# Feed-forward phase: router and gates moved within a step, gates turned in the router's bank, ScalarE's order changed

### What is the reference?

```python
def ffn(x):                                # x: 8 x 512 tokens, 128 wide
    logits = x @ router_w + router_b       # 8 experts
    gates = softmax over the 2 largest logits, zero for the others
    routed = sum over e of gates[e] * ((silu(x @ w1[e]) * (x @ w3[e])) @ w2[e])
    shared = sum over 2 shared experts of (silu(x @ w1) * (x @ w3)) @ w2
    return routed + shared
x = x + 0.5 * ffn(layernorm(x))
x = x + mamba(layernorm(x))
x = x + 0.5 * ffn(layernorm(x))
```

### Which lines change?

In a middle step TensorE's order becomes: up 0, turn of x (s+1), turn of the gates (s), down 2 (s-1), up 1, spread 1, router (s+1), down 3, up 2, spread 2, down 4, up 3, and from there as before. The turned gates go to the router's bank PS in place of PB, with a wait for the last gated product of step s-1 ahead of the first spread. VectorE's chain for the gates of s+1 is drawn together and ends ahead of product(4), and the low part of x goes ahead of the statistics. ScalarE copies the turned gates ahead of silu(1), and makes high part 1 ahead of silu(2). GpSimd does its power for the softmax ahead of low part 2.

```diff
--- before.py
+++ after.py
@@ -391,9 +391,9 @@
                 low_part(s, 1)
                 if last and next_norm:
                     next_norm.power(pool, 0, 0)
-                low_part(s, 2)
                 if not last:
                     routing.softmax_power(pool, s + 1)
+                low_part(s, 2)
                 if last and next_norm:
                     next_norm.power(pool, 1, 1)
                 low_part(s, 3)
@@ -404,7 +404,7 @@
             def gates_out(s, p):
 
                 act.wait_ge(gTp_ready, s + 1)
-                act.activation(gT[p][:, :], PB[:, :], ACT.Copy).then_inc(gT_ready, 1)
+                act.activation(gT[p][:, :], PS[:, :], ACT.Copy).then_inc(gT_ready, 1)
 
             def silu(s, p, c):
                 n, b = chunk(s, c), buf(p, c)
@@ -439,13 +439,17 @@
                 silu(s, p, 0)
                 if not last:
                     routing.x_high(act, s + 1, 1 - p, PT)
-                if not first:
+                if first:
+                    silu(s, p, 1)
+                    gates_out(s, p)
+                    high_part(s, 0)
+                else:
                     high_part(s - 1, 4)
-                silu(s, p, 1)
-                gates_out(s, p)
-                high_part(s, 0)
+                    gates_out(s, p)
+                    high_part(s, 0)
+                    silu(s, p, 1)
+                high_part(s, 1)
                 silu(s, p, 2)
-                high_part(s, 1)
                 if not first:
                     out_copy(s - 1)
                 silu(s, p, 3)
@@ -573,37 +577,37 @@
                     return
                 g = Gates(routing, dve, s + 1, 1 - p, PS)
                 product(s, p, 0)
+                routing.x_low(dve, s + 1, 1 - p, PT)
                 norm.stats(dve, s + 2)
-                routing.x_low(dve, s + 1, 1 - p, PT)
                 norm.moments(dve, s + 2, p)
                 product(s, p, 1)
                 norm.variance(dve, s + 2, p)
                 gated(s, p, 1)
                 g.logits()
-                product(s, p, 2)
                 g.largest(0)
                 g.equal(0)
                 g.order()
-                gated(s, p, 2)
                 g.first_of()
                 g.mark(0)
                 g.remove()
+                g.largest(1)
+                g.distance()
+                product(s, p, 2)
+                g.equal(1)
+                g.order()
+                g.first_of()
+                gated(s, p, 2)
+                g.mark(1)
                 product(s, p, 3)
-                g.largest(1)
                 if not first:
                     residual(s - 1)
-                g.equal(1)
-                gated(s, p, 3)
-                g.distance()
-                g.order()
-                g.first_of()
-                g.mark(1)
-                product(s, p, 4)
                 g.denominator()
                 g.weights()
-                gated(s, p, 4)
+                gated(s, p, 3)
                 g.parts()
                 g.place()
+                product(s, p, 4)
+                gated(s, p, 4)
                 if first and weights:
                     weights.taps(dve)
             run_steps(dve, step)
@@ -623,7 +627,7 @@
             def gates_turn(s, p):
 
                 pe.wait_ge(spots_ready, s + 1)
-                four(lambda cols: PB[:, cols], lambda t: spots[p][:, t, :], gTp_ready)
+                four(lambda cols: PS[:, cols], lambda t: spots[p][:, t, :], gTp_ready)
 
             def up(s, p, c):
                 n, b = chunk(s, c), buf(p, c)
@@ -680,22 +684,27 @@
                         pe.wait_ge(x_done, s - 1 + CREDIT[x_done])
                     routing.x_turn(pe, s + 1, 1 - p, PT)
                 if not first:
+                    gates_turn(s, p)
                     down(s - 1, 2)
                 up(s, p, 1)
-                gates_turn(s, p)
+                if first:
+                    gates_turn(s, p)
                 if first and loading:
 
                     pe.wait_ge(loading.gates_spreader, 1)
                     pe.wait_ge(loading.down_split, 1)
                 if not first:
-                    down(s - 1, 3)
+
+                    pe.wait_ge(h_ready, s * ROUTED)
                 gates_spread(s, p, 1)
-                up(s, p, 2)
                 if not last:
                     routing.router(pe, s + 1, 1 - p, PS)
                 if not first:
+                    down(s - 1, 3)
+                up(s, p, 2)
+                gates_spread(s, p, 2)
+                if not first:
                     down(s - 1, 4)
-                gates_spread(s, p, 2)
                 up(s, p, 3)
                 if not first:
                     back(s - 1)
```

### What did one profiled run look like?

The page is one execution under the profiler, slowest core; times in us unless marked ns, Lnnn a source line. Parts: engine busy times, 40 slices in busy tenths (PEclk is TensorE's granted clock), DMA queues, the critical chain, the costliest instruction groups (busy, mean ns, idle before and its releaser), DMA issues. The chain is left out here.

```text
span 435.3 us, 9255 instructions
## 1 busy us (share of the span) xinstructions
PE 399.8 (92%) x2646; PEld 324.7 (75%) x2646; DVE 337.1 (77%) x1183; ACT 267.7 (62%) x555; POOL 229.8 (53%) x268
## 2 busy tenths in 40 slices
PE   0899999999987778999999999999599999999995
PEld 0676778787765667888898888888477778778773
DVE  5899898888976664868677696957669988898863
ACT  3564666556665374777685958687346665665562
POOL 2465656666671345637282736445136665656552
PEclk9999999999998997999999999999989999999999
DMA  7500000000000000000000000000000000000001
GB/s 198 161 4 2 0 2 0 0 0 0 0 1 2 1 0 2 2 2 1 2 0 0 0 0 0 0 0 2 2 0 0 28 24 0 24 24 24 0 26 48
DMA packets 14569, 6.31 MB, mean 14 GB/s; under 512 B 4984, under 2 KB 14416, under 8 KB 14544
## 3 DMA queue, kind: packets, MB, share of 16 engines
q1 hardware_dynamic: 13440, 5.60, 4.7%
q10 hardware_dynamic: 1104, 0.41, 0.3%
HBM read 3.92 MB, written 2.10 MB: 14 GB/s over the span
## 5 line engine op out<-in xcount | busy, mean ns | idle before, releaser
L371 POOL TENSOR_TENSOR ffn_hl<-ffn_h,ffn_hh 128x512 fp32r<-128x512 f32 x78 | 100.8, 1293 | 76.7 <-ACT ffn_hh L420 76.5
L414 ACT ACTIVATE ffn_sil<-bank 128x512 f32<-128x512 f32 x80 | 47.8, 598 | 82.5 <-PE bank L77 82.5
L420 ACT ACTIVATE ffn_hh<-ffn_h 128x512 fp32r<-128x512 f32 x80 | 50.2, 627 | 7.1 <-DVE ffn_h L485 4.6
L477 DVE TENSOR_TENSOR ffn_pr<-ffn_sil,bank 128x512 f32<-128x512 f32 x64 | 43.3, 676 | 6.0 <-ACT ffn_sil L414 5.9
L485 DVE TENSOR_TENSOR ffn_h<-ffn_pr,bank 128x512 f32<-128x512 f32 x64 | 43.6, 681 | 3.2 <-PE bank L644 0.4
L1329 ACT ACTIVATE m_XB<-m_xdt 32x128 f32<-32x128 f32 x128 | 39.3, 307 | 1.6
L1190 POOL TENSOR_TENSOR m_rstd<-m_ve,const 128x4 f32<-128x4 f32 x8 | 8.3, 1036 | 58.1 <-DVE m_ve L1491 58.1
L75 PE MATMUL bank<-ffn_hh,wd_hi 128*128 128x512 f32 x80 | 36.4, 455 | 2.3 <-POOL ffn_hl L371 2.3
L75 PE MATMUL bank<-ffn_xh,wg_hi 128*128 128x512 f32 x80 | 33.3, 417 | 4.1 <-DVEq L494 3.3
L77 PE MATMUL bank<-ffn_xh,wg_lo 128*128 128x512 f32 x80 | 32.3, 404 | 0.0
L76 PE MATMUL bank<-ffn_xl,wg_hi 128*128 128x512 f32 x80 | 32.3, 404 | 0.0
(11 more groups left out here) (240 smaller groups left out, 1141.5 us busy)
## 6 DMA issues: line engine op xcount, KB each, us to landing
X<-L_attn_u SPq DMA_DIRECT2D x8, 256.0 KB, 4.4
out<-X SPq DMA_DIRECT2D x8, 256.0 KB, 2.3
const<-constants SPq DMA_DIRECT2D x1, 414.0 KB
wg_in<-L_ffn_routed_w SPq DMA_DIRECT2D x1, 256.0 KB, 5.8
wd_in<-L_ffn_routed_w ACTq DMA_DIRECT2D x1, 256.0 KB, 6.7
wu_in<-L_ffn_routed_w SPq DMA_DIRECT2D x1, 256.0 KB, 6.7
wo_rows<-L_attn_W_out SPq DMA_DIRECT2D x1, 128.0 KB
rbc<-L_attn_W_in SPq DMA_DIRECT2D x5, 8.0 KB
```

The lines of the kernel that those rows point to most:

```text
L371: pool.tensor_tensor(hl[c][:, :], h[c][:, :], hh[c][:, :], ALU.subtract).then_inc(hl_ready, 1)
L414: act.activation(sil[b][:, :], PG[b][:, :], ACT.Silu).then_inc(sil_ready, 1)
L420: act.activation(hh[c][:, :], h[c][:, :], ACT.Copy).then_inc(hh_ready, 1)
L477: dve.tensor_tensor(out[:, :], sil[b][:, :], PU[b][:, :], ALU.mult).then_inc(prod_ready, 1)
```

### How long did it take before?

| what | value |
|---|---|
| median of 3 runs | 438.28 us (437.75 to 446.58) |
| profiled execution, its own time | 437.1 us |
| its span | 435.3 us |
| TensorE (PE) busy | 399.8 us, 92% |
| VectorE (DVE) busy | 337.1 us, 77% |
| ScalarE (ACT) busy | 267.7 us, 62% |
| GpSimd (POOL) busy | 229.8 us, 53% |
| mean granted clock of TensorE | 0.983 |

### What was predicted before the run?

TensorE bounds the feed-forward phases, VectorE close behind. About 0.3 us a step given back against likeliest 0.6 of new waiting: net plus 0.3, or 4 us over 14 steps, giving 442 us, range 432 to 453.

### What happened to the run time?

The edit cost 2.2% of the run time.

| | before | after |
|---|---|---|
| median of the runs | 443.94 us (437.75 to 446.58, 6 runs) | 450.54 us (447.26 to 455.7, 6 runs) |
| ratio | | 1.0218, 95% interval 1.0164 to 1.0272 |
| span of the profiled execution | 435.3 us | 450.7 us |
| mean granted clock in it | 0.983 | 0.962 |
| TensorE busy | 399.8 us | 409.1 us |

The forecast was slower by 0.8%. The medians are over all executions, the ratio over those in the fast state alone. The two profiled spans differ by 15.4 us, but more of the second one ran at TensorE's lower clock. The after kernel's execution at 0.985 took 447.26 us. At 0.983 the kernel before took 437.1 us in its profiled execution and 435.56 to 436.8 us in later runs. So at one clock the difference is 10 to 12 us.

A forecast was written before the change was run, and what follows sets the result against it.

The forecast's parts named there:

- TensorE sets the pace and VectorE's order decides: Feed-forward phases: TensorE busy 19.96 of 20.00 us, VectorE 18.02; gain in TensorE's gaps, loss in VectorE's order, no work removed.
- the rest of the kernel would hardly change: First and last steps of each feed-forward phase and the middle block: hardly any change expected.
- The gain from the gates turned earlier: Spread of the gates no longer waits for ScalarE's copy: about 0.3 us a step, 4 us over some 14 middle steps.
- The earlier router: In VectorE's order before the logits: takes back its idle 1.01 us.
- The new wait: TensorE at the last spread, perhaps the third too: 0.3 to 1.0 us of new waiting a step, likeliest 0.6.
- the small operations newly ahead of gated(3): VectorE's distance through reciprocal and its product, formerly behind gated(3): chained 0.21 us apart, about 1.3 to 1.9 us with the product.
- a hold for the product with the reciprocal alone: VectorE's product with the reciprocal takes 0.76 us, ending as GpSimd's subtraction ends.
- a thing whose absence would bring a gain: Other side: VectorE's small operations not held, early router hides them; gain 0.3 to 0.4 us a step, about 433 us.
- The wait of 0.19 us: Before the change, the last spread already waited 0.19 us for gated(3), which ended at 357.36.

### Why was the prediction right in direction and too small in size?

**The main cause.** The changed kernel takes 15.07 us for a middle step where the kernel before takes 14.11, at the same granted clock; over 12 steps that is 11.5 us. The loss sits in TensorE's waits for the gated products of VectorE, 10.5 us in 13 times where it was 0.6 us in 2. These products, gated(2) and gated(3), free the bank into which TensorE spreads the gates of the next pair, so the third and the fourth spread of a step wait for them. The loss comes from one small operation of VectorE, the multiplication of the mask by the order column. In the changed kernel, in one middle step, it starts at 377.46, just behind GpSimd's subtraction of 128x512 (377.38, 1.30 us), and is held until that ends: 1.26 us in place of 0.19. With that one subtraction cut to 32 columns in the middle steps and all else as changed, a step took 14.03 us and the kernel 439.0 us, ratio 1.0021 to the kernel before; the same cut in the kernel before changed nothing (ratio 1.0008).

**That TensorE sets the pace and VectorE's order decides: right.** No work was added to either engine, and nearly all of the loss is a wait at the third and fourth spread of the gates. That the rest of the kernel would hardly change held too, in two executions that both had a mean clock of 0.983: between the two phases, from the last copy of the gates to the first, 201.29 us passed with the subtraction cut in the changed kernel, and 201.17 in the kernel before.

**The gain from the gates turned earlier, forecast at 0.3 us a step: right.** Before, the first spread began 0.44 us after the matmul ahead of it (348.62 to 349.06), and now at the usual pace (373.98 to 374.22). With the delay of the matmul that followed, 0.3 us a step were given back. The forecast counted 14 middle steps, and there are 12.

**The earlier router: right as far as it goes.** VectorE's idle 1.01 us before the logits is gone; the first of them starts at 376.55, right behind gated(1) at 375.94.

**The new wait, forecast at 0.6 us (0.3 to 1.0) a step: the step that failed.** It was 0.88 us at the third spread and 0.22 at the fourth, each with 0.1 us more on the matmul behind it, 1.3 us in all. Less the 0.3 us given back this makes 1.0 us a step, where 0.3 was forecast. The prediction had counted the small operations newly ahead of gated(3) at 0.21 us each, and a hold for the product with the reciprocal alone (0.76 us, of which it took 0.43 after the change). Its terms there, six operations at 0.21 and this product, make 2.0 us, a little over its own 1.3 to 1.9. That VectorE's small operations can be held by GpSimd's subtraction was in it, but only as a thing whose absence would bring a gain; where the holds of the new order would fall was not worked out. The prediction looked mainly at the last spread, and mentioned the third only in brackets, while the third took four fifths of the wait. Eight small operations came newly ahead of gated(2) as well, and it did not count them. With the hold gone they cost TensorE nothing, but gated(2) then ended only 0.2 us before the third spread (353.87 against 354.09), so a hold that adds 1.07 us makes TensorE 0.88 us late. The wait of 0.19 us that the prediction read at the last spread before was one of the weight load; the matmul itself came 0.23 us behind the one ahead of it, at the usual pace.

That the median after, 450.54 us, lies within the 432 to 453 us that were forecast is in part luck: the kernel before measured 443.94 us beside it, and the forecast had started from 438.28.

**What moved the hold.** By the timeline two edits meet. Since the router comes earlier, VectorE's chain follows gated(1) directly (gated(1) starts at 375.94, the first logits operation at 376.55); no run put the router back alone, so its part is argued and not shown. And ScalarE now makes high part 1 at once when gated(1) is done (376.67), ahead of silu(2), so GpSimd subtracts while the chain runs. With silu(2) ahead of high part 1 again, the subtraction came later, the hold fell on a later operation and lasted mostly 0.9 us in place of 1.26 (0.67 in one step), and a step took 14.71 us. With gated(2) put ahead of the second comparison, order and first-of, the third spread was 0.43 us late, the fourth 0.80, and a step took 15.21 us: the length of VectorE's path from product(1) to gated(3) set the step, and where gated(2) stood in it mattered little.

**The sum of the held time does not explain it.** Before, the two comparisons and the product with the reciprocal were held as well: summed over the trace, the small operations of the chain that lasted more than 0.33 us took 27.8 us before (41 of them) and 25.3 us after (29). Before, the comparisons that were held had slack behind them: in the step that was read, gated(2) ended at 354.63 and TensorE came to the third spread at its usual pace at 355.17. Cutting the subtraction in the kernel before left its step at 14.10 us.

The rule in the Trainium skill, page "SBUF — State Buffer", section "Who interferes with whom", says that a VectorE instruction with two SBUF inputs contends with a GpSimd instruction that reads SBUF, and the second to issue blocks until the first is done. The traces agree for the subtraction: 377.46 + 1.26 against 377.38 + 1.30, and 351.97 + 0.67 against 351.27 + 1.31 with ScalarE's order undone. The products of silu, with one input in PSUM, are not held in these traces: product(1) took 0.69 us at 375.05 beside two subtractions that GpSimd ran from 373.12 to 375.65. For GpSimd's short power on 128x4 the traces do not agree: it reads SBUF and is recorded with 1.04 us, and a comparison with both inputs in SBUF ran within it in 0.19 us.

What stays open: the exact 0.08 us by which a step of the run without the hold is shorter than one of the kernel before. It is less than the 0.3 us given back, because the fourth spread is still 0.15 us late there, with 0.1 us on the matmul behind it. How much of the loss the earlier router brings by itself, and how much VectorE's chain drawn together, was not measured.

### What carries over to other kernels?

When an engine's order is changed near the limit of a loop, write down for each small operation of the new order what GpSimd is doing at that moment, above all for operations of VectorE with both inputs in SBUF: a hold cost nothing where slack lay behind it, and where it stood ahead of what TensorE waited for it cost its length less the slack. An engine off the critical path, here ScalarE making one high part earlier, set when GpSimd started and so where the hold fell. Judge such a change by the length of one step at one granted clock, and by the sum of all waits on the path, since a wait made smaller at one place can come back at the next.

### What did the runs show of the hardware that was not expected?

A GpSimd instruction's recorded span is not always a hold. The power on 128x4 takes 1.04 us in the trace, and VectorE's comparison, with both inputs in SBUF, ran inside it in 0.19 us (timeline of the kernel after):

```profile
379.89 1.04 POOL L297 TENSOR_TENSOR ffn_ed<-const,ffn_dm 128x4 f32<-128x4 f32 x1 [1.22 <-DVE ffn_dm L214]
...
380.35 0.19 DVE L196 TENSOR_TENSOR ffn_eq<-ffn_lg,ffn_top 128x32 f32<-128x32 f32 x1
```

The other middle steps show the same. The subtraction of 128x512 held operations of this kind until its end, whichever of them had started inside it: each ended within 0.07 us of it. And a matmul that starts late costs a little more than its own delay: the next one follows 0.33 us behind it and not 0.235 (381.80 to 382.13), 0.1 us each time at the third and fourth spread.
